# Reordering the opening of the first attention: late value tiles in the query banks, scores and values of the first units at other places

### Which function is being tuned?

```python
q = (query @ Wq).reshape(nb, q_len, H, D).transpose(0, 2, 1, 3)      # H=32, D=128
k = (key @ Wk).reshape(nb, q_len, KVH, D).transpose(0, 2, 1, 3)      # KVH=8
v = (value @ Wv).reshape(nb, q_len, KVH, D).transpose(0, 2, 1, 3)
q = q * cos + _rotate_half(q) * sin
k = k * cos + _rotate_half(k) * sin
k = jnp.repeat(k, GROUPS, axis=1); v = jnp.repeat(v, GROUPS, axis=1)
scores = jnp.einsum('bhqd,bhkd->bhqk', q, k) / jnp.sqrt(jnp.float32(D))
scores = jnp.where(mask[:, None] == 0, -1e9, scores)
x = jnp.einsum('bhqk,bhkd->bhqd', softmax(scores), v)
return x.transpose(0, 2, 1, 3).reshape(nb, q_len, H * D) @ Wo
```

### What was edited?

The late tiles 0 and 1 go to the banks of the queries, the others to ps_b. All engines get another order in the steps (0, 0), (0, 1) and (1, 0) of layer 0. TensorE has unit 0's scores ahead of unit 1's projections, with the late tiles 4 to 7 among those, and unit 1's scores and unit 0's values behind the second projection of group 1. VectorE turns unit 0's probabilities ahead of the last rotation of unit 1, and in step (1, 0) rotates query 2 behind the maxima. GpSimd's order in step (1, 0) is unchanged.

```diff
         def kv_bank(n, i):
-            return ps_b[i % 4] if n == LATE else kv_banks[i % 4]
+            return kv_banks[i % 4] if n < LATE or i < 2 else ps_b[(i - 2) % 4]
...
-            if i < 2:
-                kv_consumed(pe, LATE - 1, 6 + i)
-            elif i < 4:
-                pe.wait_ge(kv["k_staged1"], NT * (NB - 1) + 5 + i)
+            if i < 4:
+                kv_consumed(pe, LATE - 1, 4 + i)
+            elif i < 6:
+                pe.wait_ge(kv["k_staged1"], NT * (NB - 1) + 3 + i)
...
-            if i == 0:
-                kv_keys_t(pe, NB - 1, NT - 1)
...
@@ att_pe, project @@
                 if lay == 0:
-                    if not (isinstance(g, int) and n < 2):
+                    if isinstance(g, int) and n < 2:
+                        kv_consumed(pe, LATE, n)
+                    else:
                         pe.wait_ge(*c("q_read", n - 1))
...
@@ att_pe, step (0, 0) @@
-                    for i in range(3):
-                        kv_late_tile(pe, i)
-                    for j in range(J):
-                        project(g, h, j)
-                        kv_late_tile(pe, 3 + j)
+                    kv_late_tile(pe, 0)
+                    kv_late_tile(pe, 1)
+                    kv_keys_t(pe, NB - 1, NT - 1)
+                    project(0, 0, 0)
+                    project(0, 0, 1)
+                    kv_late_tile(pe, 2)
+                    project(0, 0, 2)
+                    project(0, 0, 3)
+                    kv_late_tile(pe, 3)
+                    return
+                if first_scores(lay, g, h):
+                    score(0, 0, 0)
+                    project(0, 1, 0)
+                    kv_late_tile(pe, 4)
+                    kv_late_tile(pe, 5)
+                    project(0, 1, 1)
+                    kv_late_tile(pe, 6)
+                    kv_late_tile(pe, 7)
+                    project(0, 1, 2)
+                    project(0, 1, 3)
+                    return
+                if lay == 0 and isinstance(g, int) and (g, h) == (1, 0):
+                    project(1, 0, 0)
+                    project(1, 0, 1)
+                    score(1, 1, 0)
+                    values(0, 0, 0)
+                    project(1, 0, 2)
+                    project(1, 0, 3)
+                    for t in range(PAIRS):
+                        project_out(0, 0, 0, t)
                     return
...
@@ att_act, step (0, 1) @@
+                    kv_values_hi(act, LATE, 4)
+                    exponentials(0)
+                    kv_values_hi(act, LATE, 5)
+                    att_wq_high(act, 0, 1, 0)
+                    kv_values_hi(act, LATE, 6)
+                    att_wq_high(act, 0, 1, 1)
+                    kv_values_hi(act, LATE, 7)
+                    att_wq_high(act, 0, 1, 2)
+                    probs_high(0)
+                    att_wq_high(act, 0, 1, 3)
+                    for j in range(J):
+                        wo_high(0, j)
+                    return
...
@@ att_pool, step (0, 1) @@
+                    att_shift(pool, lay, us)
                     added(0)
+                    split((), (0,))
+                    att_normalise(pool, lay, us)
                     added(1)
-                    att_shift(pool, lay, us)
-                    split((), (0,))
+                    split((), (1,))
                     added(2)
+                    split((), (2,))
                     added(3)
-                    split((), (1,))
-                    att_normalise(pool, lay, us)
-                    split((), (2, 3))
+                    split((), (3,))
...
@@ att_dve, step (0, 1) @@
-                    rotated(0)
-                    rotated(1)
                     turn_scores(us, 1 - h)
                     maxima(us)
-                    kv_values_lo(dve, LATE, NT - 1)
+                    rotated(0)
+                    kv_values_lo(dve, LATE, 4)
+                    sums(us)
+                    kv_values_lo(dve, LATE, 5)
+                    rotated(1)
+                    kv_values_lo(dve, LATE, 6)
+                    kv_values_lo(dve, LATE, 7)
                     rotated(2)
+                    turn_probs(us)
                     rotated(3)
-                    sums(us)
-                    rotate(uq + 1, 0, 0)
-                    turn_probs(us)
-                    rotate(uq + 1, 0, 1)
                     att_probs_low(dve, lay, us)
...
@@ att_dve, step (1, 0); what was there came from the general order, whose rotations 0 and 1 had been done ahead @@
+                    rotated(0)
+                    rotated(1)
+                    turn_scores(us, 1 - h)
+                    out_low(up, 0)
+                    out_low(up, 1)
+                    maxima(us)
+                    rotated(2)
+                    out_low(up, 2)
+                    out_low(up, 3)
+                    rotated(3)
+                    end(0)
+                    sums(us)
+                    end(1)
+                    end(2)
+                    turn_probs(us)
+                    end(3)
+                    return
```

More of the change, by code:

```diff
@@ L986, in step @@
                     project(g, h, 0)
-                if first_scores(lay, g, h):
-                    project(g, h, 1)
                 if do_score and lay == 0:
                     score(us, 1 - h, g if h else g - 1)
-                if first_scores(lay, g, h):
-                    kv_late_tile(pe, NT - 1)
                 if do_project:
-                    if not first_scores(lay, g, h):
-                        project(g, h, 1)
+                    project(g, h, 1)
                     if at_first:
@@ L1110, in step @@
                     kv_values_hi(act, LATE, 0)
+                    kv_values_hi(act, LATE, 1)
                     kv_stage_keys(act, NB - 1, NT - 1)
-                    for i in range(1, NT - 1):
-                        kv_values_hi(act, LATE, i)
+                    kv_values_hi(act, LATE, 2)
+                    kv_values_hi(act, LATE, 3)
+                    return
                 if first_scores(lay, g, h):
-                    kv_values_hi(act, LATE, NT - 1)
+                    kv_values_hi(act, LATE, 4)
[11 more added lines that the diff above has]
+                    return
                 if do_finish and h == 0 and not (isinstance(g, int) and g == 1):
@@ L1145, in step @@
                     att_wq_high(act, lay, g + 1, 3)
-                if first_scores(lay, g, h):
-                    wo_high(0, 0)
-                    wo_high(0, 1)
                 if second_first_scores(lay, g, h):
@@ L1155, in step @@
                     probs_high(us)
-                if first_scores(lay, g, h):
-                    wo_high(0, 2)
-                    wo_high(0, 3)
             if lay:
@@ L1418, in step @@
                 if lay == 0 and isinstance(g, int) and (g, h) == (0, 0):
[L1419 to L1423, removed]
+                    kv_values_lo(dve, LATE, 0)
+                    kv_values_lo(dve, LATE, 1)
+                    rotated(0)
+                    rotated(1)
+                    kv_values_lo(dve, LATE, 2)
+                    rotated(2)
+                    rotated(3)
+                    kv_values_lo(dve, LATE, 3)
                     return
-                rotated_ahead = lay == 0 and isinstance(g, int) and (g, h) == (1, 0)
-                if not rotated_ahead:
+                if lay == 0 and isinstance(g, int) and (g, h) == (1, 0):
                     rotated(0)
+                    rotated(1)
+                    turn_scores(us, 1 - h)
+                    out_low(up, 0)
+                    out_low(up, 1)
+                    maxima(us)
+                    rotated(2)
+                    out_low(up, 2)
+                    out_low(up, 3)
+                    rotated(3)
+                    end(0)
[4 more added lines that the diff above has]
+                    end(3)
+                    return
+                rotated(0)
                 if do_score:
```

### What did one profiled run look like?

One profiled execution on the slowest core, in us unless ns is written; L12 is line 12 of the kernel. 1 busy time (PEld: TensorE's weight loads), 2 busy tenths in 40 slices (PEclk: granted clock), 3 DMA queues, 4 the chain that ended last, 5 costly groups with the idle time before them and its releaser, 6 DMA issues.

```text
span 1240.4 us, 16897 instructions
## 1 busy us (share of the span) xinstructions
PE 1194.8 (96%) x6188; PEld 949.3 (77%) x6188; DVE 828.4 (67%) x1446; ACT 423.9 (34%) x734; POOL 577.7 (47%) x399
## 2 busy tenths in 40 slices
PE   7999999899999999999899999999999999999997
PEld 6887878677777778777678887777777777777776
DVE  4656644978788887788963225586566757656795
ACT  5144151322212222222344113534444443444432
POOL 4431431757667676675344112335454545545500
PEclk9999999999999999999999999999999999999999
DMA  7844625522121221212110002122122212211101
GB/s 271 254 149 149 211 101 180 205 86 77 49 78 68 85 76 43 78 40 76 69 60 35 1 0 86 60 79 76 51 76 76 76 44 74 76 51 37 74 1 68
DMA packets 57584, 106.86 MB, mean 86 GB/s; under 512 B 3776, under 2 KB 36544, under 8 KB 52160
## 3 DMA queue, kind: packets, MB, share of 16 engines
q1 hardware_dynamic: 57008, 105.17, 24.7%
q0 software_dynamic: 384, 1.05, 0.2%
q10 hardware_dynamic: 144, 0.00, 0.0%
HBM read 78.95 MB, written 27.26 MB: 86 GB/s over the span
## 4 chain that ended last, share of the span: by engine, by line
PE 70%; DVE 13%; POOL 8%; issue 6%; ACT 3%; DMA 0%; POOLq 0%; DVEq 0%; ACTq 0%
PE ps_b L226 11%; PE ps_b L227 11%; PE ps_b L228 11%; PE ps_q L226 9%; PE ps_q L227 9%; PE ps_q L228 9%; DVE r_s L1317 3%; PE ps_b L950 2%; PE ps_s L923 2%; POOL qT L1199 2%; POOL wo_lo L1192 2%; POOL wq_lo L717 1%; PE ps_q L910 1%; POOL p_sb L769 1%; DVE o_lo L1360 1%
## 5 line engine op out<-in xcount | busy, mean ns | idle before, releaser
L226 PE MATMUL ps_q<-hT_hi,wq_hi 128*128 128x512 f32 x512 | 207.2, 405 | 4.6 <-ACT qT L1066 4.1
L227 PE MATMUL ps_q<-hT_lo,wq_hi 128*128 128x512 f32 x512 | 200.1, 391 | 0.0
L228 PE MATMUL ps_q<-hT_hi,wq_lo 128*128 128x512 f32 x512 | 199.6, 390 | 0.0
L226 PE MATMUL ps_b<-wo_hi,o_hi 128*128 128x512 f32 x440 | 172.9, 393 | 6.4 <-POOL wo_lo L1192 6.4
L227 PE MATMUL ps_b<-wo_lo,o_hi 128*128 128x512 f32 x440 | 172.1, 391 | 0.0
L228 PE MATMUL ps_b<-wo_hi,o_lo 128*128 128x512 f32 x440 | 171.9, 391 | 0.0
L1199 POOL TENSOR_TENSOR qT<-q_t 128x512 f32<-128x512 f32 x64 | 88.8, 1387 | 91.3 <-DVE q_t L1295 91.3
L226 PEld LDWEIGHTS ps_q<-hT_hi,wq_hi 128*128 128x128 f32 x512 | 96.1, 188 | 40.8 <-issue 13.5
L1360 DVE TENSOR_TENSOR o_lo<-ps_b,o_hi 128x512 fp32r<-128x512 f32 x128 | 82.1, 684 | 65.4 <-ACT o_hi L1104 64.0
L1369 DVE SCALAR_TENSOR_TENSOR x_sb<-ps_b,gates,x_sb 128x512 f32<-128x512 f32 x120 | 86.1, 724 | 52.9 <-PE ps_b L228 52.3
L717 POOL TENSOR_TENSOR wq_lo<-wq_raw,wq_hi 128x512 fp32r<-128x512 f32 x64 | 89.3, 1399 | 56.3 <-ACT wq_hi L711 56.3
(11 more groups left out here) (271 smaller groups left out, 2488.6 us busy)
## 6 DMA issues: line engine op xcount, KB each, us to landing
wq_raw<-in_wq SPq DMA_DIRECT2D x16, 1024.0 KB, 4.8
wo_raw<-in_wo SPq DMA_DIRECT2D x16, 1024.0 KB, 4.9
kT<-kT_spill SPq DMA_DIRECT2D x32, 256.0 KB, 3.4
v_hi<-v_hi_spill SPq DMA_DIRECT2D x16, 512.0 KB, 3.7
v_lo<-v_lo_spill SPq DMA_DIRECT2D x16, 512.0 KB, 4.6
v_hi_spill<-vs_hi SPq DMA_DIRECT2D x12, 512.0 KB, 5.9
v_lo_spill<-vs_lo SPq DMA_DIRECT2D x12, 512.0 KB, 6.7
kw_raw<-in_wk SPq DMA_DIRECT2D x4, 1024.0 KB, 8.9
```

Source lines behind the costliest of these rows:

```text
L226: nc.tensor.matmul(dst, l_hi, r_hi, start=first, stop=False)
L227: nc.tensor.matmul(dst, l_hi, r_lo, start=False, stop=False)
L228: return nc.tensor.matmul(dst, l_lo, r_hi, start=False, stop=last)
```

### How long did it take before?

| what | value |
|---|---|
| measured, median of 3 | 1242.37 us (1242.19 to 1243.41) |
| the profiled execution: its time, its span | 1242.58 us, 1240.4 us |
| PE, DVE, ACT, POOL busy | 96%, 67%, 34%, 47% |
| one late tile or one projection, 12 matmuls on PE | 2.72 us |
| VectorE, one rotation | 0.69 + 0.69 + 0.68 us |
| VectorE, turn of the scores, mask (alone, beside GpSimd) | 1.25, 1.23, 2.28 us |
| VectorE, maxima; out_low of two tiles | 1.21 + 0.77, 1.29 us |
| VectorE, turn of the probabilities of unit 0, at 234.56 us; their low half | 1.25, 1.51 us |
| GpSimd, addition of a query; low half of wo | 1.30, 1.26 us |
| PE clock granted, 240 to 248 us; 248 to 256 us | 1.00; 0.79 |

### What was predicted before the run?

TensorE was taken to bound this stretch, with the same matmuls reordered; the output projection starting near 251.3 to 252.4 instead of 247.8 us adds 3.5 to 4.6 us, giving 1246.3 us, range 1240.5 to 1249.5.

### Did it help?

New time over old: 1.0051, so slower.

The changed kernel took 1249.18 us (median of 6 runs, 1246.66 to 1252.01) beside 1242.51 us for the kernel before (6 runs): a ratio of 1.0051, 95% interval 1.004 to 1.0062, slower by 0.5%. The profiled execution took 1252.01 us with a span of 1249.8 us, the slowest of the six.

A forecast was written before the change was run, and what follows sets the result against it.

The forecast's parts named there:

- the first hold: VectorE's turn of unit 0's probabilities waits for late spills until near 231.5; TensorE idles from 230.3 to 235 us.
- A term that was left out: Slow matmuls were forecast only behind the output projection's wait, as before, where they cost some 1.7 us more.
- The second hold: Wo's last split, behind query 2's late rotation, holds unit 0's output projection until 251.3 to 252.4 instead of 247.8 us.
- Later stages give nothing back: Stages after the output projection are bound by TensorE, so the delay of 3.5 to 4.6 us stays.
- The opposite way: Spills land before about 228 us, VectorE is never held, projection near 245, about 1239.5 us; chance of faster 0.18.

The follow-up runs named there:

- a second set: The changed kernel run once more with no edit: 1249.79 us (4 runs; ratio 1.0066 to the kernel before).

### Why was the prediction right, and where it was too small?

The kernel got slower by 0.5% (1249.18 against 1242.51 us), as forecast in direction; the forecast was 1246.3 us with a range of 1240.5 to 1249.5, that is 3.9 of the 6.7 us that it cost. The median lies 0.3 us inside the range; three of the six runs, and all four of a second set (1249.66 to 1250.03 us), lie above it.

**Main cause.** Two holds in a row delay the first output projection of the first attention. First, VectorE's turn of unit 0's softmax probabilities overwrites buffers from which the late value tiles are still being spilled, so it waits for these spills; the change let the last tiles end later and put this turn ahead of the rotation of unit 1's last query. VectorE stood for 6.66 us, until the spill landed at 235.83 us, and TensorE idled 6.79 us for the bank that this rotation frees. Second, the change moved query 2's rotation, which had followed the scores' turn and mask, behind two low halves of the values' output and the maxima (1.3 and 2.0 us) as well; GpSimd adds that query before it splits the last part of wo, so TensorE idled another 4.07 us before the projection, which began at 256.80 instead of 247.80 us. The same wait had been there before (3.71 us); the first hold did not shorten it, as VectorE, on which it depends through GpSimd, had been held too. With the last tiles' spills moved early and nothing else changed, the 6.79 us fell to 0.2 and the kernel took 1241.3 us. With GpSimd's split put ahead of that addition, the second wait went and it took 1242.4 us: the projection still came 3.2 us later than before, counted from the first late tile, but 3.0 us were saved behind it at the full clock. With that and the rotation ahead of the turn it took 1240.4 us. Early spills alone and GpSimd's order alone thus each return the whole loss. The rotation put ahead of the turn alone returns only 2.0 us (1247.1 us): VectorE still stood until the spills landed (turn at 234.25 us), so the rotation of query 2, on which the second wait depends, came only 2.5 us earlier. The holds are not additive, as the landed spills start both. Query 2's rotation put back ahead of the maxima was not run.

**The first hold, right in kind, too short in size.** The forecast had the turn of the probabilities start at 231.5 us. In a second profile of the changed kernel, of a run of 1249.75 us whose opening ran at the full clock as before, it started at 234.0 (its first late tile started 0.15 us later than before). The terms: the spill of tiles 4 to 6 was issued from 221.3 us (220.8 forecast) and took 4.5 us (4.5); the value loads with the gaps around them 1.4 us (0.8); the last tile's spill 4.0 us (3.7); from its last issue to landing 2.8 us (1.7). The largest miss of this step is thus the landing, 1.1 us. The list of DMAs shows the last term directly. In the kernel before, the last tile's spills, of 64 KB each:

```profile
v_hi_spill<-vs_hi SPq DMA_DIRECT2D x4, 64.0 KB, 2.0
v_lo_spill<-vs_lo SPq DMA_DIRECT2D x4, 64.0 KB, 1.7
```

and in the changed one (last column: median us from issue to landing):

```profile
v_hi_spill<-vs_hi SPq DMA_DIRECT2D x4, 64.0 KB, 4.5
v_lo_spill<-vs_lo SPq DMA_DIRECT2D x4, 64.0 KB, 3.3
```

In the kernel before, these spills were issued 2 us after the value loads (at 221.6 and 224.3 us), now right behind them (228.3 and 228.9). That they queue behind the loads' bytes fits this; it was not run by itself. The Trainium skill, "DMA: Bandwidth & Descriptors", in its section on the anatomy of one DMA, puts a nearly constant cost of about 2 us on a transfer issued by GpSimd, mostly until the last byte is confirmed. The spills here are issued by SyncE; the 1.7 and 2.0 us of the kernel before lie near that figure, and the 3.3 and 4.5 us of the changed one above it.

**A term that was left out: the clock after the first hold.** The forecast counted slow matmuls only behind the output projection's wait. The 6.8 us of idle time also dropped the granted clock: group 1's second projection began with matmuls of 0.63 us instead of 0.39, with the clock granted at 0.50 from 237 to 241 us in the second profile, which is the 1.2 GHz level. That projection took 4.7 us there (237.42 to the scores at 242.09; 4.3 us in the first profile) instead of 2.7. VectorE's next rotation waited for it: VectorE idled 1.63 us there in the second profile. The Trainium skill, "TensorE: Matmul & The Clock Gate", in the part on the clock gate, says that the engine's clock falls to half when it idles; the trace agrees: granted clock 0.50, and these matmuls start 0.43 us apart instead of 0.23.

**Luck in the size.** From the release at 235 us the terms that the forecast names (2.7 for the projection, 1.95 for the scores, 10.5 behind them) add up to about 250.1 us, 2.3 us later than before; it says 251.3 to 252.4, with no term for the other 1.2 to 2.3 us. Against 250.1 us, the second profile's 254.97 is made up of 2.4 us by which TensorE was released later (237.42), 1.95 us of slow matmuls in that projection, 0.3 us until VectorE had rotated and could turn the scores, and 0.15 us behind that.

**The second hold was right.** The forecast was that, behind unit 1's scores, the turn and mask, two low halves of the values' output, the maxima, the rotation of query 2, its addition and the split of wo take 10.5 us (2.5 + 1.3 + 2.0 + 2.15 + 2.5) and hold the projection. The second profile has 10.6 us from the turn at 244.36 to the projection at 254.97.

**Later stages give nothing back: right.** After the first output projection starts, the program takes 992.6 us before, 993.0 and 992.6 us in the two profiles of the changed kernel. (In the first of these the projection's slow matmuls cost 1.2 us more, and later ones, 522 us behind it in the other two, are missing.) Together: the projection was forecast 3.5 to 4.6 us later than before and came 7.0 to 8.6 us later, reckoned from the first late tile.

**The opposite way, an early landing of the spills** and some 1239.5 us, did not happen in the changed kernel. The run with the last tiles' spills moved early is that case made by hand: 1241.3 us, with the output projection at 246.85 us instead of the supposed 245, since the wait for the split of wo stays (4.17 us).

### What carries over to other kernels?

An engine runs its instructions in the written order, so an instruction that waits on something slow (here the landing of a spill) must not stand ahead of one that frees a bank for the busiest engine. Before moving work earlier, walk each engine's order and ask for every wait what stands behind it, through GpSimd too. The Trainium skill, "PSUM — Partial Sum Buffer", in its section on engine and sequencer instructions, calls the VectorE and GpSimd queues strict FIFO; the 6.66 us in which a ready rotation did not run agree. Price two holds on one path together, by when the last of them releases, and count the slow matmuls behind each idle stretch of some microseconds.

### What did the runs show of the hardware?

- Idle time of TensorE costs more than its length. Behind waits of 3.6 to 6.0 us ahead of the first output projection, its matmuls took some 0.63 us instead of 0.39 for the first 2.9 to 5.9 us; behind the 1.77 us in the kernel with both the split of wo and the last rotation moved ahead, the first took 0.47 us and none 0.63. What remains after the start of that projection differs by 2.8 us (992.6 against 989.8 us). Of this, 1.6 us lie ahead of the next scores, which start 15.4 us after it in the kernel before and 13.8 us after it in the other. Another 1.5 us arise 387 us later, in the last output projection of the first attention, behind the same waits of 1.7 and 0.8 us in both. The kernel before has five matmuls of 0.63 us or more there, the other none. One of them, in the timeline of TensorE, before and in the other kernel:

```profile
635.27 0.63 PE L227 MATMUL ps_b<-wo_last_lo,o_hi 128*128 128x512 f32 x1
```

```profile
633.03 0.39 PE L227 MATMUL ps_b<-wo_last_lo,o_hi 128*128 128x512 f32 x1
```

  All five profiles with slow matmuls in the first output projection have this second stretch too (4 to 8 matmuls), the two without have not; why is open.
- The same 2.29 us wait ahead of the first late tile was followed by low-clock matmuls (0.63 us) in one profile of the changed kernel and by 0.39 us in the other (and in all five profiles of the other kernels), 1.5 us of difference with the same program.
- Small spills of 64 KB landed in 1.7 to 2.0 us (medians of four) when issued 2 us behind two loads of 512 KB, and in 3.3 to 4.5 us when issued right behind them.
